# Fewer moving columns in second halves and in the last query tile, and another spread of weight transposes

**Profile.** One profiled execution on the slowest core, in us unless ns is written; L12 is line 12 of the kernel. 1 busy time (PEld: TensorE's weight loads), 2 busy tenths in 40 slices (PEclk: granted clock), 3 DMA queues, 4 the chain that ended last, 5 costly groups with the idle time before them and its releaser, 6 DMA issues.

```text
span 306.8 us, 5282 instructions
## 1 busy us (share of the span) xinstructions
PE 283.1 (92%) x1892; PEld 220.8 (72%) x1892; DVE 212.8 (69%) x501; ACT 144.0 (47%) x282; POOL 73.2 (24%) x100
## 2 busy tenths in 40 slices
PE   2838699999989998999999999999999999999995
PEld 1613254554457776787887899999899899999994
DVE  6899977987498766433457946878677669576741
ACT  1051335342525334333334446688567566755721
POOL 7036003310297246600003412420002002020202
PEclk9999999999999999999999999999999999999999
DMA  5763895011125400033300000000000100000010
GB/s 189 244 236 137 260 385 211 35 65 41 37 101 211 140 3 2 10 131 137 137 2 0 1 2 0 0 3 0 0 2 3 36 0 20 18 2 35 2 36 30
DMA packets 10970, 22.29 MB, mean 73 GB/s; under 512 B 950, under 2 KB 966, under 8 KB 10938
## 3 DMA queue, kind: packets, MB, share of 16 engines
q1 hardware_dynamic: 8772, 16.80, 15.6%
q0 software_dynamic: 800, 2.62, 2.3%
q10 hardware_dynamic: 1366, 2.45, 2.2%
HBM read 15.60 MB, written 6.26 MB: 71 GB/s over the span
## 4 chain that ended last, share of the span: by engine, by line
PE 79%; DVE 13%; issue 2%; DMA 2%; ACT 2%; DVEq 0%; ACTq 0%
PE banks L1337 14%; PE banks L1323 9%; PE banks L1276 8%; PE banks L1211 8%; PE banks L1432 8%; PE banks L1373 7%; PE banks L1416 7%; PE banks L1164 6%; PE banks L1454 5%; DVE key_hot L864 4%; DVE row_hot L871 2%; DMA raw<-in_L_gnn_W_qkv_dram 2%; PE banks L1312 1%; PE banks L1444 1%; PE banks L1205 1%
## 5 line engine op out<-in xcount | busy, mean ns | idle before, releaser
L980 DVE CUSTOM_DVE_ANT_0 s_sb<-banks,mask_add 128x640 f32<-128x640 f32 x40 | 32.6, 820 | 13.1 <-PE banks L1373 12.9
L1164 PE MATMUL banks<-key_hot,row_hot 128*128 128x480 f16 x120 | 32.4, 418 | 9.1 <-DVE key_hot L864 9.1
L643 ACT ACTIVATE p_sb<-s_sb,neg_max 128x640 f32<-128x640 f32 x40 | 33.0, 824 | 11.4 <-DVE neg_max L980 11.2
L864 DVE TENSOR_SCALAR key_hot<-iota,picked 128x480 f16<-128x480 f16 x120 | 36.8, 373 | 0.0
L1276 PE MATMUL banks<-adjT,h 128*128 128x320 f16 x240 | 33.1, 299 | 2.0 <-DVE zT_even L923 1.4
L1276 PEld LDWEIGHTS banks<-adjT,h 128*128 128x128 f16 x240 | 23.2, 98 | 11.9 <-DVE zT_even L923 1.7
L1164 PEld LDWEIGHTS banks<-key_hot,row_hot 128*128 128x128 f16 x120 | 12.5, 105 | 26.4 <-DVE key_hot L864 9.5
L528 POOL TENSOR_TENSOR msgT<-msg_f,msgT 128x128 fp32r<-128x128 f32 x20 | 8.6, 460 | 90.6 <-ACT msgT L725 90.6
L1416 PE MATMUL banks<-ident,p_sb 128*128 128x128 f32 x200 | 29.5, 275 | 0.5 <-ACT pT L711 0.3
L1337 PE MATMUL banks<-w_hl,zT_even 128*128 128x512 f32 x120 | 29.8, 398 | 0.0
L1373 PE MATMUL banks<-k_hi,q_st 128*128 128x320 f32 x80 | 26.2, 336 | 0.0
(11 more groups left out here) (188 smaller groups left out, 503.2 us busy)
## 6 DMA issues: line engine op xcount, KB each, us to landing
w_self<-in_L_gnn_W_self_dram SPq DMA_DIRECT2D x3, 1024.0 KB, 9.8
raw<-in_L_gnn_W_rel_dram SPq DMA_DIRECT2D x3, 1024.0 KB, 15.3
raw<-in_L_gnn_W_qkv_dram SPq DMA_DIRECT2D x3, 1024.0 KB, 5.5
sorted_rows<-zero_rows ACTq DMA_DIRECT2D x1, 1792.0 KB, 10.7
self_rows<-hs SPq DMA_DIRECT2D x7, 256.0 KB, 2.1
hs<-sorted_rows SPq DMA_DIRECT2D x1, 1280.0 KB, 7.6
xs<-in_x_dram SPq DMA_DIRECT2D x1, 1024.0 KB
raw<-in_L_gnn_W_ff_dram SPq DMA_DIRECT2D x1, 1024.0 KB
```

The costliest lines, as they stand in the source:

```text
L643: nc.scalar.activation(p_sb[:, n % NPR, :], s_sb[:, n % NS, :], ACT.Exp, scale=-1.0, bias=neg_max[:, it, h:h + 1], accum_out=denom[:, it, ...
L864: return nc.vector.tensor_scalar(to_key, iota[:], float(KEYS * w), key, ALU.add, ALU.is_equal)
L980: nc.vector.tensor_tensor_reduce(s_sb[:, n % NS, :].rearrange("p (a j) -> p a j", a=2), banks[:, c:c + 2, 0:HALF], mask_add[:, it, :].rear ...
L1164: mm(banks[:, w % 2, 0:KEYS], row_hot[:, w % 2, k, :], key_hot[:, w % 2, k, :], start=(k == 0), stop=True, skip_group_check=True).then_inc ...
```

**Old kernel.**

| what | before |
|---|---|
| median of 3 runs | 308.79 us (308.68 to 308.94) |
| profiled execution, its span | 308.52 us, 306.8 us |
| TensorE matmul busy | 283.1 us (92%), 1892 instructions |
| TensorE weight load busy | 220.8 us (72%) |
| VectorE busy | 212.8 us (69%) |
| ScalarE busy | 144.0 us (47%) |
| GpSimd busy | 73.2 us (24%) |
| chain of waits, share of TensorE | 79% |
| chain of waits, share of VectorE | 13% |

**Reference program.**

```python
h = relu(layernorm(x))                            # layer 1: relations
agg = segment_sum((h @ W_rel[type])[src] + b_rel[type], dst)
x = x + relu(h @ W_self[node_type] + b_self[node_type] + agg)
h = relu(layernorm(x))                            # layer 2: attention over edges, 8 heads of 64
Q, K, V = split(h @ W_qkv.T + b_qkv)
att = softmax over the edges of a receiver of (Q[dst] . K[src]) / 8
x = x + (sum over edges of att * V[src]) @ W_ff.T + b_ff
```

**Modification.** The second halves of aggregation and queries move 306 columns instead of 320; the copies out of the banks still read 320. Three small matmuls write columns 306 to 319 of banks 5 to 7 once, early, so that these hold values. Transposes of the last query tile take 113 partitions and write 113 columns, and its value products move 113. The twelve weight units that stand 3, 3, 3, 3, 0 behind the five gemms of the second relation stand 3, 3, 2, 2, 2.

```diff
-            schedule += [("gemm", 1, it)] + wt_units[3 * it:3 * it + 3]
+            schedule += [("gemm", 1, it)] + wt_units[(0, 3, 6, 8, 10)[it]:(3, 6, 8, 10, 12)[it]]
...
+            for b in (5, 6, 7):
+                mm(banks[:, b, NK - HALF:HALF], ident16[:], ident16[:, 0:NP - NK], start=True, stop=True)
...
-                    cols = slice(half * HALF, (half + 1) * HALF)
+                    cn = KEY_COLS[half]
+                    cols = slice(half * HALF, half * HALF + cn)
...
-                            ins = mm(b[:, 0:HALF], h16[:, p, jt, feats], adj[:, jt, r, cols],
+                            ins = mm(b[:, 0:cn], h16[:, p, jt, feats], adj[:, jt, r, cols],
...
-                    cn = KEY_COLS[half] if kind == "k" else HALF
+                    cn = KEY_COLS[half]
...
-                        ins = nc.tensor.transpose(banks[:, 5 + n % 2, i * P:(i + 1) * P],
-                                                  p_sb[:, h % NPR, jt * P:(jt + 1) * P], ident[:])
+                        rows = P if h < (NT - 1) * H else LAST
+                        ins = nc.tensor.transpose(banks[:, 5 + n % 2, i * P:i * P + rows],
+                                                  p_sb[0:rows, h % NPR, jt * P:(jt + 1) * P], ident[0:rows, 0:rows])
...
-                             ins = mm(pv_place(it, a)[64 * hh:64 * hh + 64],
-                                     v_sb[:, jt, h * DK:(h + 1) * DK], pT[:, s, :],
+                            rows = P if it < NT - 1 else LAST
+                            ins = mm(pv_place(it, a)[64 * hh:64 * hh + 64, 0:rows],
+                                     v_sb[:, jt, h * DK:(h + 1) * DK], pT[:, s, 0:rows],
```

**Estimate beforehand.** The prediction took TensorE, busy 92% of the span, to set the end through its instruction pitch. Its terms, 0.55 + 0.3 + 0.5 + 0.5 + 0.5 - 0.3 = 2.05 us gained, gave 306.7 us, range 305.8 to 307.9 us.

**After the run.** Faster: a run takes 0.51% less time than it did.

With the change the kernel takes 307.33 us (median of 10 runs, 306.84 to 308.65); the kernel before, on the same chip, takes 308.78 us (10 runs). The ratio is 0.9949 with a 95% interval of 0.9935 to 0.9962, so 1.2 to 2.0 us are gone. The profiled execution took 306.88 us with a span of 305.1 us, against 306.8 us before.

The account below looks back on a forecast made before the run.

Parts of the forecast that it names:

- the main mechanism: Where the change acts, TensorE sets the end; its instruction pitch follows the moving columns, 14 fewer of 320 saving about 6 ns.
- Aggregation, forecast 0.55 us: Of 240 aggregation matmuls 120 shrink, about 6 ns each; about 95 count, after TensorE's waits for VectorE: 0.55 us gained.
- Last query tile, forecast 0.5 us for transposes and 0.5 us for value products: In the last query tile, 40 transposes save 13 ns each, 80 value matmuls 7 ns each: 0.5 us gained from either.
- weights of 113 partitions: Last tile's transposes lose load overlap, pitch 110 to about 250 ns, costing 5.6 us: 312.9 us; slower by over 0.2%: 0.03.
- Queries, forecast 0.3 us: Of the query products, 48 matmuls shrink by 6.4 ns each: 0.3 us gained.
- Weight transposes, forecast 0.5 us net: Second relation's weight transposes: a 0.91 us transfer wait goes, 0.4 us returns as the fourth unit waits; net 0.5 us gained.
- Early matmuls, forecast 0.3 us of cost: Three added matmuls on the early path cost an estimated 0.3 us, passed on by VectorE.

**Why the prediction was nearly right, and which terms were too large.**

The forecast was 306.7 us, 2.05 us off. Measured are 307.33 us, 1.45 us off by the medians and 1.2 to 2.0 us by the interval. Direction and the main mechanism held; the sum was some half a microsecond too large.

**The main cause of the gain.** TensorE runs nearly without a gap in the stretches concerned (from 282 to 301 us it is busy throughout, before and after), and its pitch goes with the moving columns. Narrower matmuls gave 0.57 us in the aggregation, 0.19 in the queries and 0.92 in the last query tile, 1.68 us together, by the starts in the two timelines. The last query tile at 113 columns, put alone into the kernel before, took 307.52 against 308.49 us: the largest share, and the only part whose own time is clear of noise. The other parts are read from the traces alone. The granted clock was 1.00, the upper of its two levels, in every stretch up to 301 us, before and after, so none of this is the clock.

**Aggregation, forecast 0.55 us: right.** The first 50 or so matmuls were counted out because TensorE waits there for VectorE, and so it came: that wait grew from 1.36 to 1.42 us. Behind it 110 matmuls went from 15.12 to 14.79 us and 80 from 10.87 to 10.63 us. By the shapes in the trace 100 of these 190 are narrowed, where about 95 had been counted, and they gained 0.57 us, 5.7 ns each, where 6 ns had been counted.

**Last query tile, forecast 0.5 us for transposes and 0.5 us for value products: right, the first a little large.** From its first transposes to the last output product the tile took 16.79 instead of 17.71 us, 0.92 us less. 40 value products went from 2.33 to 2.08 us, twice, 0.50 us. The transposes gave the other 0.42 us. It had been feared that weights of 113 partitions would lose the overlap of weight load and matmul and that the pitch of a transpose would rise from 110 to 250 ns. That did not come: eight transposes took 0.78 instead of 0.88 us, 98 ns each. The load itself is no shorter, as the groups of the weight queue from 281 to 300 us show, first before, then after (busy us, mean ns):

```profile
L1416 PEld LDWEIGHTS banks<-ident,p_sb 128*128 128x128 f32 x41 | 4.9, 141 | 0.6 <-issue 0.3
```

```profile
L1420 PEld LDWEIGHTS banks<-ident,p_sb 113*128 113x128 f32 x40 | 4.4, 141 | 0.6 <-issue 0.2
```

141 ns either way. The Trainium skill's page "TensorE: Matmul & The Clock Gate", section "LDWEIGHTS (loading the stationary operand)", says that the weight load's time depends on the weight's columns and not on the contraction rows. The trace agrees, since the columns stayed 128.

**Queries, forecast 0.3 us: mis-sized, 0.19 us.** The query products run in eight units of 12, of which every second is narrowed, and all four narrowed ones were counted, at 6.4 ns a matmul. Where the chain shows such a unit, it went from 1.75 to 1.70 us, some 5 ns a matmul. And the first of the four brought nothing: three units behind the start of the queries TensorE's weight queue already waited for ScalarE's copy out of the bank it needs. The timeline of the weight queue and ScalarE before:

```profile
199.11 0.94 ACT L619 ACTIVATE qk_f<-banks,bqk 128x320 f32<-128x320 f32 x2
199.69 1.46 PEld L1323 LDWEIGHTS banks<-h2T,wqT 128*128 128x128 f32 x10 [0.20 <-ACT qk_f L619]
```

and after:

```profile
198.56 0.94 ACT L619 ACTIVATE qk_f<-banks,bqk 128x320 f32<-128x320 f32 x2
199.14 1.43 PEld L1326 LDWEIGHTS banks<-h2T,wqT 128*128 128x128 f32 x10 [0.28 <-ACT qk_f L619]
```

The wait grew by 0.08 us, about what the narrowed unit ahead of it had saved: this load comes 0.55 us earlier, no more than the 0.56 us by which the queries had begun earlier.

**Weight transposes, forecast 0.5 us net: mis-sized, 0.30 us.** With the transposing units spread 3, 3, 2, 2, 2, a wait of 0.91 us for a transfer of raw weights was to go, and a wait for a copy was to come where four units now stand in a row on three banks. The first went as foreseen. The second was put at 0.4 us and was 0.61 us. One copy had been counted, 0.68 us on VectorE, but a bank comes free only after two in series, ScalarE's and then VectorE's:

```profile
152.41 1.08 ACT L610 ACTIVATE wvT<-banks 128x512 fp32r<-128x512 f32 x2 [2.75 <-PE banks L1315]
153.11 1.29 DVE L928 TENSOR_TENSOR wvT<-banks,wvT 128x512 fp32r<-128x512 f32 x2 [2.55 <-ACT wvT L610]
...
153.86 0.66 PE L1315 MATMUL banks<-ident,raw 128*128 128x128 f32 x4 [0.61 <-DVE wvT L928]
```

ScalarE starts at 152.41, VectorE at 153.11, and TensorE goes on at 153.86 us. With this spread alone in the kernel before, the same 0.61 us appeared, the stage was 0.22 us shorter, and the whole took 308.43 against 308.49 us, which the interval does not tell from nothing.

**Early matmuls, forecast 0.3 us of cost: right at their place, uncertain at the end.** The three small matmuls that write columns 306 to 319 once delay VectorE's next step from 15.53 to 15.79 us. With them moved to a later window, 0.26 us came back there and 0.15 us where aggregation begins, and the kernel took 306.77 us at the same ratio to the kernel before. Aggregation begins at 81.30 and 81.37 us in two kernels with them at the early place and at 80.97, 81.14 and 81.15 us in three without (a fourth, at 81.57 us, had started its first one-hot products 0.41 us later), so the price there lies between 0.15 and 0.40 us. That the single pair of traces gives 0.33 us, so near to the forecast, is partly luck.

**What is left open.** The stages of the two traces add up: 0.57 + 0.19 + 0.92 + 0.30 - 0.33 = 1.65 us, beside 1.7 us of span. Two of the terms were too large, by 0.2 and 0.1 us, and the transposes by nearly 0.1. The starts of aggregation, however, differ by 0.17 us between kernels with the same work ahead of it (80.97 and 81.14 us), so single traces carry no more precision than that, and the last 0.2 us between 1.45 us by the medians and 1.7 us of span are not assigned.

**What to carry to other kernels.**

Where TensorE is without gaps, moving columns that carry only padding cost time, and removing them paid nearly in proportion here: 5.7 of 6 ns for an aggregation matmul, 10.5 of 13 ns for a transpose. Count only the matmuls behind the last wait that stands ahead of them. When work is moved away from a wait, look at what it now stands beside: units in a row on a ring of banks are paced by the whole way out of a bank, all copies in series, not by one of them. A repair that the new shape needs, here three small matmuls, should stand where its engine waits anyway, and a gain of that size needs the trace, since the times do not resolve it.

**What was not expected of the hardware.**

The three early matmuls move only 14 columns each, yet push back what follows by 0.27 us. The timeline of TensorE there, before:

```profile
12.86 0.45 PE L1170 MATMUL banks<-type_mask,below 128*128 128x15 f32 x2
13.14 2.27 PE L1173 MATMUL banks<-type_mask,ones 128*128 128x15 f32 x10
```

and after:

```profile
12.86 0.27 PE L1171 MATMUL banks<-ident 128*128 128x14 f16 x3
12.98 0.59 PE L1172 MATMUL banks<-type_mask,below 128*128 128x15 f32 x2
13.41 2.27 PE L1175 MATMUL banks<-type_mask,ones 128*128 128x15 f32 x10
```

The three themselves hold TensorE for 0.12 us, 40 ns each (12.86 to 12.98). The larger part of the delay, 0.15 us, is in the two f32 matmuls behind them, which take 0.43 us until the next one starts (12.98 to 13.41) instead of 0.28 us (12.86 to 13.14). Before, the weight load for these two started at 12.46 us, while the one-hot products still ran; after, it starts at 12.96 us, behind the loads for the three. That the later load is what costs the 0.15 us is read from these two traces, and no run shows it alone.
